# Attention and routed experts on 8 cores: the last sixteen tiles scored first, their contexts taken last, with the first sixteen tiles' experts between them

### What is the reference?

```
q, k, v = split(x @ W_qkv + b_qkv)
ctx = softmax(q @ k.T / 32) @ v                    # 4096 x 4096 scores
h = layernorm(x + ctx @ W_out + b_out)
# 16 consecutive rows are a group; each of 64 experts takes one row of each group
logits = h.group @ controller + tie                # 16 x 64 for each group
perm = (logits == max over the 16 rows)            # 0 or 1
sel = perm.T @ h.group                             # the row that each expert takes
inner = relu(sel @ f1[expert] + bias)              # 1024 -> 64
out = perm @ (inner @ f2[expert])                  # 64 -> 1024, sent back to its row
y = layernorm(h + out)
```

### What was edited?

The scores and contexts of tiles 0 to 15 run as before. Then the scores of tiles 16 to 31 run alone, in the order 20 to 31, 17, 18, 19, 16, on two sets of four banks in turn; their transposed exponentials are stored in HBM (512 KB a half), all but the last two. Then the contexts of tiles 16 to 31 run in 256 pieces of four matmuls, with the exponentials loaded again, and between the pieces stand the gathers, both products and the sums of tiles 0 to 15. What is left for after the last context are the gathers, products and sums of tiles 16 to 31. A gather now covers four tiles and both halves of 64 rows, in matmuls of 64 rows by 128 columns into two banks (two row strips), and one copy takes 128x1024 in place of 128x512. The first product runs in matmuls of 128 columns in place of 256, twice as many. The weights' casts to bf16 are done by step 32, and those of the second product are read twice.

```diff
+LATE = 16
+LATE_ORDER = [*range(20, 32), 17, 18, 19, 16]
...
+    pt_d = nc.dram_tensor("ptsp", [32 * 128, 2048], BF16, kind="Internal").ap()
...
+    def p_of(n, p):
+        o = P_ODD if n >= 2 * LATE + 3 and n % 2 else P
+        return A[:, o + p * 1024:o + (p + 1) * 1024]
...
+    score_base = lambda n: 4 if n > 2 * LATE and n % 2 else 0
...
+    GE, G1, G2 = 266, 22, 141
+    late_i = lambda g, off: [LATE + p for p in range(16) if g == (2 * p + 2) * 8 + off]
+    pair_g = lambda s: G1 + 7 * s // 4
+    pairs_at = lambda g: [s for s in range(64) if pair_g(s) == g]
+    parts_at = lambda g: [(w, half) for w in range(16) for half in range(2) if pair_g(4 * w + 5 + half) == g]
+    chunk_g = lambda c: G2 + 29 * (c // 8) // 2 + (0, 1, 2, 4, 5, 6, 8, 9)[c % 8]
+    chunks_at = lambda g: [c for c in range(64) if chunk_g(c) == g]
+    swaps_at = lambda g: [j for j in range(8) if chunk_g(8 * j + 7) + 1 == g]
+    sum_g = lambda cp: chunk_g(8 * (cp // 4) + 7) + 6 + (0, 2, 5, 8)[cp % 4]
+    sums_at = lambda g: [cp for cp in range(32) if sum_g(cp) == g]
...
+        def late_context(g):
+            q, v, part = g // 8, g // 4 % 2, g % 4
+            for kt in range(part * 4, part * 4 + 4):
+                w = ready(*([late_pt_at(q), *([pt_at(62 + q, 1)] if q < 2 else [])] if kt == v == 0 else []), *(taken(v) if kt == 0 else []))
+                mm = e.matmul(bank(v), late_pt_of(q)[:, kt * 128:(kt + 1) * 128],
+                              V[:, (q % 2 * 16 + kt) * 1024 + v * 512:(q % 2 * 16 + kt) * 1024 + (v + 1) * 512], start=kt == 0, stop=kt == 15)
+                mm._maybe_wait_ge(w)
+            if part == 3:
+                mm.then_inc(t_cl, 1)
+                free[v] = (v_mg, 2 * q + v + 1)
...
-        def gather(u, b):
-            ec, c, bk = u // 8, u % 8, gather_bank(u, b)
-            for k in range(4):
-                t = b * 4 + k
-                w = ready(*([pb_at(ec, b // 2), *taken(bk)] if k == 0 else []),
-                          *([(l_hl[hl_of[t] + 10 * (u // 4)], 16)] if u in (0, 4) else []))
-                o = PB[ec % 2] + t * 128
-                mm = e.matmul(bank(bk)[:, k * 128:(k + 1) * 128], B[:, t * 1024 + c * 128:t * 1024 + (c + 1) * 128], A[:, o:o + 128],
-                              start=k == 0, stop=k == 3)
-                mm._maybe_wait_ge(w)
+        def gather(be, wn, x):
+            eh, c, b0 = wn // 8, wn % 8, gather_bank(be, wn, x)
+            for t in range(4):
+                o, p = (4 * x + t) * 1024 + c * 128, (4 * x + t) * 128
+                for r in range(2):
+                    w = ready(*([pb_at(be, eh, x), *taken(b0, b0 + 1)] if t == r == 0 else []),
+                              *([(l_hl[x], 16 * be + 16), *([(l_hl[4], 16)] if be == 1 and x == 3 else [])] if c == t == r == 0 else []))
+                    mm = e.matmul(bank(b0 + r)[:, t * 128:(t + 1) * 128], H_OF[be][64 * r:64 * r + 64, o:o + 128],
+                                  PB_OF[be][eh][64 * r:64 * r + 64, p:p + 128], start=t == 0, stop=t == 3)
+                    mm._maybe_wait_ge(w)
             mm.then_inc(t_ga, 1)
-            free[bk] = sel_at[u, b]
-
-        def product1(u, parts=(0, 1), pairs=range(8)):
-            c = u % 8
-            lo, hi = (0 if 0 in parts else 96), (128 if 1 in parts else 96)
-            opens = c == 0 and lo == 0
-            w = ready((l_f1[u % 4], 16 * (u // 4 + 1)), *(sel_at[u, b] for b in range(lo // 16, hi // 16)), *(taken(4 + pairs[0] // 2) if opens else []))
-            o = F1S + (u % 4) * 1024
-            sel = A[:, SEL + (u % 2) * 4096:SEL + (u % 2 + 1) * 4096].rearrange("p (g e n) -> p g e n", g=2, e=16)
-            for pl in pairs:
-                out = PS[:, 2048 + pl * 256:2048 + (pl + 1) * 256].rearrange("p (g n) -> p g n", g=2)
+            free[b0] = free[b0 + 1] = sel_at[be, wn, x]
...
+            sel = SEL_OF[be][wn % 2].rearrange("p (g e n) -> p g e n", g=2, e=32)
+            for pl in pls:
+                out = PS[:, 2048 + pl * 128:2048 + (pl + 1) * 128].rearrange("p (g n) -> p g n", g=2)
...
+                    mm = e.matmul(out[64 * r:64 * r + 64], F1_OF[be][wn % 4][:, (pl * 2 + r) * 64:(pl * 2 + r + 1) * 64],
+                                  sel[:, :, 4 * (pl // 2) + 2 * r + pl % 2], start=c == 0 and pl % 4 == 0, stop=c == 7 and pl % 4 == 3)
...
+        def sum_pair(cp):
+            j, c4 = cp // 4, cp % 4
+            bk = 6 + cp % 2
+            w = ready(*taken(bk), hr_at(cp))
+            e.matmul(bank(bk), IDT[:], hrv(cp), start=True, stop=False)._maybe_wait_ge(w)
+            w = ready((v_sw, j + 1))
+            vals = EVALS[j % 2].rearrange("p (g d k w) -> p g d k w", g=16, k=2, w=2)
+            for ti in range(2):
+                i = 2 * c4 + ti
+                t = j // 4 * 8 + i
+                for k in range(4):
+                    mm = e.matmul(bank(bk)[32 * k:32 * k + 32, ti * 256:(ti + 1) * 256], PC[:, t * 128 + k * 32:t * 128 + (k + 1) * 32],
+                                  vals[:, group_of(i, k), :, k % 2], start=False, stop=ti == 1, tile_position=(0, 32 * k))
+                    mm._maybe_wait_ge(w if ti == k == 0 else None)
+            mm.then_inc(t_cb, 1)
+            free[bk] = (c_fin, cp + 1)
...
+        for n in range(2 * LATE):
+            if (n + 1) % 8 == 0:
+                q_block(n + 1)
+            scores(n + 1)
+            context(n)
+            for i in logits_in(n):
+                logits(i)
+            for i in turned_in(n):
+                turn_perm(i)
+        for n in range(2 * LATE, NH - 1):
+            if (n + 1) % 8 == 0:
+                q_block(n + 1)
+            scores(n + 1, range(3))
+            if n == 33:
+                turn_perm(LATE - 2)
+                logits(LATE - 1)
+            if n == 35:
+                turn_perm(LATE - 1)
+            scores(n + 1, range(3, 4))
+        for g in range(GE):
+            for s in pairs_at(g):
+                gather(0, s // 4, s % 4)
+            for wn, half in parts_at(g):
+                product1(0, wn, range(8 * half, 8 * half + 8))
+            for c in chunks_at(g):
+                product2(c // 8, c % 8)
+            for cp in sums_at(g):
+                sum_pair(cp)
+            if g < 256:
+                for i in late_i(g, 10):
+                    logits(i)
+                for i in late_i(g, 14):
+                    turn_perm(i)
+                late_context(g)
+
+        gather(1, 0, 0)
+        gather(1, 0, 1)
+        gather(1, 1, 0)
+        gather(1, 1, 1)
+        logits(NT - 1)
+        turn_perm(NT - 1)
+        gather(1, 0, 2)
+        gather(1, 1, 2)
+        gather(1, 0, 3)
+        product1(1, 0)
+        gather(1, 1, 3)
+        for wn in range(2, 17):
+            if wn < 16:
+                gather(1, wn, 0)
+                gather(1, wn, 1)
+            product1(1, wn - 1, range(8))
+            if wn < 16:
+                gather(1, wn, 2)
+                gather(1, wn, 3)
+            product1(1, wn - 1, range(8, 16))
...
-        for j in range(16):
+        for j in range(8, 16):
...
+        def take(be, wn, x):
+            if taker[be, wn, x] == "C":
+                w = ready(*([p1_at[be, wn - 2]] if wn >= 2 else []), ga_at[be, wn, x])
+                e.activation(sel_of(be, wn, x), picked(gather_bank(be, wn, x)), AF.Identity)._maybe_wait_ge(w).then_inc(c_sel, 1)
...
+        def late_merge(q, v):
+            i = LATE + q // 2
+            x = xv_of(i)[:, v * 512:(v + 1) * 512]
+            w = ready(*([(v_wt, 7 * NT)] if q == v == 0 else []), *([late_x_at(i)] if q % 2 == v == 0 else []),
+                      *([(v_mg, 2 * q + v - 1)] if q % 2 else []), (t_cl, 2 * q + v + 1))
+            o = (i - LATE) * 2 + q % 2
+            e.scalar_tensor_tensor(x, bank(v), LW[:, o:o + 1], x, ALU.mult, ALU.add)._maybe_wait_ge(w).then_inc(v_mg, 1)
...
+            if n >= 2 * LATE and n < NH - 2:
+                e.wait_ge(*pt_at(n, 0))
+                a = e.dma_start(pt_d[(n - 32) * 128:(n - 31) * 128, :], A[:, PT + (n % 2) * 2048:PT + (n % 2 + 1) * 2048])
+                a._wait_ge(*pt_at(n, 1)).then_inc(l_ps[n % 2], 16)
+
+        e.wait_ge(l_gl, 16)
+        e.wait_ge(t_sc, 4 * NH)
+        for eh in range(2):
+            choices(0, eh, 0)
+            choices(0, eh, 1)
...
-                if n >= 2 and p == 0:
+                if 2 <= n < 2 * LATE + 2 and p == 0:
                     e.wait_ge(t_ct, n - 1)
-                a = e.dma_start(pt_of(n, p).rearrange("p (c r) -> p c r", c=8), A[:, P + p * 1024:P + (p + 1) * 1024], transpose=True)
+                if n >= 2 * LATE + 2 and p == 0:
...
+        def load_late_pt(q):
+            c = piece_of(q)
+            if q == 2:
+                e.wait_ge(*pt_at(NH - 2, 0))
+                e.wait_ge(*pt_at(NH - 2, 1))
+                e.wait_ge(*kept_at(NH - 3))
+                e.wait_ge(*kept_at(NH - 4))
+            else:
+                e.wait_ge(t_cl, 2 * (q - 2))
```

(200 more changed lines are left out.)

658 lines of the change are left out of this document (334 added, 324 removed).

### What did one profiled run look like?

One profiled execution on the slowest core, in us unless ns is written; L12 is line 12 of the kernel. 1 busy time (PEld: TensorE's weight loads), 2 busy tenths in 40 slices (PEclk: granted clock), 3 DMA queues, 4 the chain that ended last, 5 costly groups with the idle time before them and its releaser, 6 DMA issues.

```text
span 1501.9 us, 21375 instructions; the slowest of 8 cores (1493.3 to 1502.0 us)
## 1 busy us (share of the span) xinstructions
PE 1417.1 (94%) x8720; PEld 668.3 (44%) x8720; DVE 763.9 (51%) x1476; ACT 486.0 (32%) x825; POOL 149.1 (10%) x185
## 2 busy tenths in 40 slices
PE   5999999999999999999999999999999979987784
PEld 2444444444444444444444444444444447752221
DVE  2344334534543543543445344345445537789987
ACT  3331022122122122122122212222212137888997
POOL 0000000000000000000000000000001022201554
PEclk9999999999999999999999999999999989986777
DMA  8984004646362753476345474446324276612447
GB/s 272 319 252 124 0 17 73 96 71 91 72 122 46 113 91 65 88 109 90 71 91 94 62 120 89 64 85 116 60 56 97 53 223 226 197 51 78 163 164 257
DMA packets 224450, 170.11 MB, mean 113 GB/s; under 512 B 175296, under 2 KB 191824, under 8 KB 223328
## 3 DMA queue, kind: packets, MB, share of 16 engines
q1 hardware_dynamic: 217008, 135.90, 38.2%
q0 software_dynamic: 6912, 32.30, 11.4%
q10 hardware_dynamic: 432, 0.54, 0.1%
HBM read 118.62 MB, written 41.94 MB: 107 GB/s over the span
## 4 chain that ended last, share of the span: by engine, by line
PE 83%; ACT 7%; DMA 5%; DVE 3%; issue 2%; SPq 1%; DVEq 0%; ACTq 0%
PE ps L393 29%; PE ps L407 28%; PE ps L382 7%; PE ps L369 7%; PE ps L441 3%; ACT arenaA L691 3%; PE ps L322 2%; PE ps L460 2%; DMA arenaA<-arenaA 2%; PE ps L528 1%; PE ps L420 1%; DMA vw<-wqt 1%; DMA vw<-wkt 1%; ACT arenaA L704 1%; DMA vw<-wo 1%
## 5 line engine op out<-in xcount | busy, mean ns | idle before, releaser
L407 PE MATMUL ps<-vw,arenaA 128*128 128x512 bf16 x2048 | 452.7, 379 | 4.1 <-DMA arenaA<-arenaA 2.4
L393 PE MATMUL ps<-xT,arenaA 128*128 128x512 bf16 x2048 | 452.5, 379 | 0.8 <-ACT arenaA L633 0.8
L407 PEld LDWEIGHTS ps<-vw,arenaA 128*128 128x128 bf16 x2048 | 200.2, 98 | 246.3 <-DMA arenaA<-arenaA 3.4
L819 DVE TENSOR_REDUCE small<-ps 128x1 f32<-128x512 f32 x256 | 175.0, 684 | 253.4 <-PE ps L393 249.7
L633 ACT ACTIVATE arenaA<-ps,small 128x1024 bf16<-128x1024 f32 x128 | 141.5, 1110 | 497.2 <-DVE small L832 497.2
L393 PEld LDWEIGHTS ps<-xT,arenaA 128*128 128x128 bf16 x2048 | 198.2, 98 | 233.0 <-ACT arenaA L633 1.1
L853 DVE SCALAR_TENSOR_TENSOR arenaA<-ps,small,arenaA 128x1024 f32<-128x1024 f32 x32 | 41.1, 1284 | 151.1 <-PE ps L407 151.1
L382 PE MATMUL ps<-xT,arenaA 128*128 128x512 bf16 x512 | 111.8, 379 | 0.0
L691 ACT ACTIVATE arenaA<-ps 128x1024 bf16<-128x1024 f32 x107 | 107.7, 1054 | 10.8 <-PE ps L528 10.3
L369 PE MATMUL ps<-arenaA,xT 128*128 128x512 bf16 x512 | 110.8, 379 | 0.0
L626 ACT ACTIVATE arenaA<-ps,ubias 128x512 bf16<-128x512 f32 x64 | 44.0, 688 | 163.1 <-PE ps L382 163.1
(11 more groups left out here) (101 smaller groups left out, 1004.0 us busy)
## 6 DMA issues: line engine op xcount, KB each, us to landing
vw<-xt SPq DMA_DIRECT2D x32, 512.0 KB, 10.1
arenaA<-x SPq DMA_DIRECT2D x32, 512.0 KB, 8.3
y<-arenaA SPq DMA_DIRECT2D x33, 256.0 KB, 3.1
f1b<-f POOLq DMA_DIRECT2D x32, 256.0 KB, 6.9
hsp<-arenaA POOLq DMA_DIRECT2D x32, 256.0 KB, 4.6
f2b<-f POOLq DMA_DIRECT2D x32, 256.0 KB, 7.3
arenaA<-f1b SPq DMA_DIRECT2D x32, 256.0 KB, 3.6
vw<-f2b SPq DMA_DIRECT2D x8, 1024.0 KB, 6.2
```

The source lines that it names most:

```text
L393: mm = e.matmul(bank(kb), A[:, QP + c * 512 + (i % 4) * 128:QP + c * 512 + (i % 4 + 1) * 128], B[:, c * S + h * 2048 + kb * 512:c * S + h ...
L407: mm = e.matmul(bank(bk), A[:, PT + (n % 2) * 2048 + kt * 128:PT + (n % 2) * 2048 + (kt + 1) * 128], V[:, (h * 16 + kt) * 1024 + v * 512:( ...
L819: e.reduce_max(sm(n // 2, kb), bank(kb), AX.X)._wait_ge(t_sc, 4 * n + kb + 1).then_inc(v_mx, 1)
```

### How fast was the old version?

| | before |
|---|---|
| time, median of 3 (lowest to highest) | 1507.59 us (1506.86 to 1510.24) |
| span of the profiled execution, slowest core | 1502.0 us |
| spans of the 8 cores | 1493.3 to 1502.0 us |
| PE busy | 1417.1 us (94%) |
| DVE busy | 763.9 us (51%) |
| ACT busy | 486.0 us (32%) |
| DMA moved | 170.11 MB, mean 113 GB/s |

### What was predicted before the run?

TensorE was to bound the kernel to the last context (1218 + 80 = 1298 us), copies mostly behind it: 18 of fill, 40 of units, 92 of rounds, 1448 of span, 1454 with launch; predicted 1457 us, 1425 to 1495.

### Did it help?

Change in run time: +5.5%.

| | before | after |
|---|---|---|
| time, median | 1507.22 us (1505.82 to 1510.24, 4 runs) | 1589.01 us (1587.25 to 1598.29, 4 runs) |
| span of the profiled execution, slowest core | 1502.0 us | 1588.3 us |
| PE busy | 1417.1 us (94%) | 1410.7 us (89%) |
| DMA moved | 170.11 MB | 235.19 MB |

The ratio is 1.0549, 95% interval 1.0513 to 1.0586: slower by 82 us, where 50 us less were forecast. TensorE is busy for 6 us less than before, so the added 86 us of span are idle time of TensorE, not more arithmetic.

A forecast was written before the change was run, and what follows sets the result against it.

The forecast's parts named there:

- Nothing is lost before the last context of tile 15: Contexts of tiles 0 to 15: no loss named; only about 80 us of moved work added to the old 1218 us.
- The steps with scores alone just fit beside their stores: Scores of tiles 16 to 31: each half's transposes, store and loads barely fit 7.07 us, with 0 to 15 us lost.
- the way to slower that I had called the strongest: Transposes and stores stretch a half to 9.2 us, loads stall the interleaved phase: 66 us, time 1520 us; slower 0.07.
- The interleaved work costs about 80 us: Under TensorE's late contexts: 18 us for half the gathers, 20 first product, 28 second, 14 sums; last context near 1298 us.
- a few microseconds between the phases: Up to the last context: the only allowance beside the moved work's 80 us in its end near 1298 us.
- About 18 us of fill behind the last context: Last tile's normalization, turned logits, choices and load of h, about 18 us, which only four gathers can cover.
- 16 units at about 2.5 us: Gathers and first product left behind the last context: 40 us, with the copies setting the pace.
- Eight rounds in about 92 us: Second product at the end: eight rounds in place of sixteen, about 92 us with the drain.

### Why was the prediction wrong?

The time was forecast as 1457 us (range 1425 to 1495), and it is 1589.0. The reasoning put half of the expert work under the contexts, paid TensorE's time for it there, and took the gain behind the last context. The main cause of the outcome is that this half costs 133 us under the contexts, where 80 and "a few" were forecast, and that the stages behind them gave back 77 us, where 134 were forecast. Against the forecast span of 1448 us the misses on the slowest core are 30 us ahead of the last context of tile 15, 53 from there to the last context, 38 in the fill behind it and 19 in the units: 140 us together. The terms in turn:

1. Nothing is lost before the last context of tile 15: wrong, 30 us were. The change does the weights' casts to bf16 (DMAs that read f32 and write bf16), the same bytes, in 32 steps in place of 52, and the transposed exponentials that the contexts wait for come late: 27.9 us of waits on the slowest core, 2.2 before. With the casts alone spread over 60 steps the kernel took 1568.0 us, 21 less. The slowest transpose landed after 11.9 us there, after 28.7 in the changed kernel. The prediction put this term at nothing and gave no reason, and its row of DMA times is of a stretch without casts. The Trainium skill, "DMA: Bandwidth & Descriptors", section "Issuing engines are not separate DMA queues", says that DMAs of any issuing engine run on the same 16 engines and interleave. That casts issued by GpSimd can delay transposes issued by SyncE follows from it, and the run with the casts spread agrees (27.9 us of waits fell to 0.7).

2. The steps with scores alone just fit beside their stores: right. They took 257.9 us on every core, with TensorE busy for 256.3 of 258 and the DMA engines for 0.67. Of the way to slower that I had called the strongest, the 9.2 us a half in these steps did not happen; the stalls for weights and exponentials between the contexts did, at 6.7 and 4.2 us.

3. The interleaved work costs about 80 us, with "a few microseconds between the phases": the work was sized right as a sum, the phase was not, and this is the largest miss. Gathers 21, first product 19, second 22, sums 19 us are 81 (start to start in the slowest core's trace, idle time left out). The single terms had been 18, 20, 28 and 14, so that the sum came out is partly luck. But the phase lasts 363 us from its first context matmul to its last. Contexts at the 0.216 us a matmul that they took in the kernel before are 221 us, logits and turned permutations 8, the moved work 81, together 310. The other 52 are what the prediction left out. About 31 us are idle, in some twenty waits, for copies from the one pair of banks that the early gathers have, for the first merge, for the first stored exponentials, for weights. Another 21 us are in the context matmuls themselves (242 us for 1024 of them, not 221), and about 10 of these have a plain cause in the timeline:

```profile
1152.83 1.04 PE L475 MATMUL ps<-vw,arenaA 128*128 128x512 bf16 x4
1153.70 0.22 PE L499 MATMUL ps<-identb,permC 128*128 128x128 bf16 x1
1153.76 1.03 PE L475 MATMUL ps<-vw,arenaA 128*128 128x512 bf16 x4
1154.72 0.40 PE L509 MATMUL ps<-arenaA,xT 64*128 64x128 bf16 x8
```

A piece of four context matmuls takes 0.87 us to the next start when a matmul on the whole array follows (128*128, here L499, a turned permutation), and 0.96 or 0.97 us when one on a part of it follows (64*128, here a gather, 128*64 or 64*64). At full clock the last matmul of a piece takes 309 to 312 ns before such a change, and 216 ns otherwise, in every run; the slowest core has 103 such changes in this phase. The Trainium skill, "TensorEngine Tiling (Array Packing)", section "Tiling Modes", says that a change of tiling mode drains the engine; these 0.09 us a change agree with it. Some 5 us more lie in matmuls at the lower of the two clock levels, the longest stretch of them behind waits of 5.3 and 4.2 us (granted clock 0.80 from 1045 to 1062 us), and the rest in matmuls just ahead of a wait, which are counted to their end. No run changes the number of changes or of waits alone. Without the second product's 15 MB of loads in this phase it was 3.5 us shorter, so traffic isn't its main cost.

4. About 18 us of fill behind the last context: wrong, and the largest single wait. TensorE waited 38.2 us for GpSimd, whose queue had four normalizations and stores of tiles 8 to 15 (about 9.3 us each) ahead of the choices that gathers need; the fifth gather came 55.5 us behind the last context. I had counted the last tile's chain only and not followed what else stood in GpSimd's queue. With the choices ahead of them the fifth gather came 20 us earlier but the time fell by 8 us only, to 1581.1. Weights of the first product now came late, as they stood in SyncE's queue behind loads that wait for just those normalizations. With choices first, casts spread, the last stores of the result's final 256 columns issued by GpSimd, and the first product's weights ahead of the second's, the kernel took 1538.0 us. The weights' order, the last of these changes, is worth 24 of the 51 us on top of the others; what it would give by itself was not measured.

5. 16 units at about 2.5 us: wrong, 3.44 us (a unit is the gathers and the first product for one eighth of the columns and half of the experts), and 59 in place of 40 us with the ends. I had divided the copies' time by two engines. But a copy of 128x1024 takes both banks of a gather, there are two pairs of banks, one for each engine, and so a gather (0.50 us with its waits) and a copy (1.22 us) take turns. With half of each copy left out the first units took 2.38 us, TensorE without a gap; in the later ones the DMA engines were busy throughout (339 GB/s), TensorE waited 9.3 us for weights, and the stretch became only 3 us shorter.

6. Eight rounds in about 92 us: right, 91.9.

The outcome in one sum, slowest cores: +30 us to the end of tile 15's contexts, +133 from there to the last context, -2 for the units and -75 for the rounds, 86 us of span. The main cause is that moving half of the expert work costs 133 us under the contexts, against 75 saved in the rounds behind them. The stretch between, 117 us before, was forecast at 58 and took 115, since the wait for GpSimd and the one-deep bank pairs filled it. With the queue orders and casts mended that stretch falls to 87, and the change still loses: 1538.0 us, 1.0225 of the kernel before. What is left of the loss is the interleaved phase, 363 us long in that kernel too. Its parts are read from the trace; no experiment shortened it by more than 4 us.

### What carries over to other kernels?

Work put under a busy engine costs that engine's time for it plus every wait and every change of mode that it brings. Here 81 us of work came to 133, so compare that with what the stage behind gives back, not the busy times alone. Each change from a matmul on the whole array to one on a part of it cost 0.09 us, so fewer and longer rows of moved work would pay less of it; that is an estimate, no run tried it. Before counting on a shorter last stage, list for each in-order queue what stands ahead of its first instruction, and follow it to what it waits for in turn. Mending one link (20 us) gave 8 until the loads behind it were reordered too. And a copy twice as wide saves instructions, but with the same number of banks it halves the buffers: a turn took 1.72 us, 1.22 of copy and 0.50 of waiting for the next gather.

### What did the runs show of the hardware?

- Gathers as pairs on two row strips run faster than one full-height matmul, by less than two: eight matmuls of 64x128 by 128 columns took 0.33 us start to start in the interleaved phase (1150.41 to 1150.74 us below), 41 ns each, against 62 ns (16 in 1.00 us) for 128 rows in the kernel before. The number of these matmuls is the same for the same result, as the choices are block-diagonal, so the gathers got 1.5 times faster. With half the copies left out, eight took 0.31 us.

```profile
1150.41 0.40 PE L509 MATMUL ps<-arenaA,xT 64*128 64x128 bf16 x8
1150.74 1.04 PE L475 MATMUL ps<-vw,arenaA 128*128 128x512 bf16 x4
```

- A context matmul of 128x512 took 216 ns to the next start at full granted clock, but 309 to 312 ns when a matmul on half of the array's rows or columns came next, in the changed kernel and in all six of its variants.
- DMA transposes beside stores of 512 KB a step kept pace at one half every 7.07 us, and even with casts added (the DMA engines busy for 0.88 of the time on core 7) the steps with scores alone grew by only 1.3 us (medians of the cores).
